# A two-layer CIN recommender tower on eight cores: w2 loaded in two lots, contractions spread over the chunk, x0 from its own copy, last layers beside the last tiles

### Which function is being tuned?

```python
def _cin_layer(x0, xk, W, b):
    out = jnp.einsum('bhd,bmd,shm->bsd', xk, x0, W) + b[None, :, None]
    return jax.nn.relu(out)
x1 = _cin_layer(e, e, W1, b1)      # W1 is 128 x 39 x 39
x2 = _cin_layer(e, x1, W2, b2)     # W2 is 128 x 128 x 39
z = jnp.concatenate([x1.sum(axis=-1), x2.sum(axis=-1)], axis=-1)
h = jnp.concatenate([z, dense_ctx], axis=1)
h = jnp.maximum(h @ W_top1 + b_top1, 0.0)
h = jnp.maximum(h @ W_top2 + b_top2, 0.0)
y = h @ W_top3
```

### What was edited?

Four things. The pieces 2 to 4 of w2 are loaded when chunk 0's gathers have landed, and the last piece is split into its high and low parts later. The seven edges of the chunks from 6 on are multiplied one tile earlier, before the gathers of that period, and contracted evenly over the chunk. x0 of the chunks from 1 on is transposed from a 39-row copy of its own (flat) instead of from fac. The dense layers are done in parts: of rows 0 to 127, 128 to 231 and 232 to 255 in layer 1, the first two beside the last tiles, and layer 2 of the first 128 rows there too. Chunk 1's edges are also moved by five to six slots, and the counts of filler matmuls change.

```diff
--- before.py
+++ after.py
...
 PIECES = 5
-EARLY_PIECES = 3
+EARLY_PIECES = 2
+FIRST_LOADS = 2
 PIECE_BANKS = NB // PIECES
...
 BLOCKS = 4
-H1_BANK = [X1, (NS - 6) % RING]
-H2_BANK = [(NS - 3) % RING, (NS - 4) % RING]
-Y_BANK = (NS - 5) % RING
+H1_BANK = [X1, X1, (NS - 4) % RING]
+H2_BANK = [X1, (NS - 5) % RING]
+Y_BANK = (NS - 6) % RING
 DUE = {}
 STEPS = 40
-NEXT_MULTIPLY_AT = [1] * KT
-NEXT_AT = [6] * KT
+NEXT_MULTIPLY_AT = [7] * KT
+NEXT_AT = [11] * KT
 TURN_X0_AT = 20
...
 PAIRS_IN = [[0, 1, 2], [3, 4], [5, 6], []]
-WARM = 13
-WARM_AT_END = 1
+WARM = 10
+WARM_AT_END = 3
+LAST_LOW_AT = 1
 HIGH_W1_AT, LOW_W1_AT = SLOT0[4], SLOT0[5]
-LAYER1_AT = [SLOT0[NT - 3] + 2, SLOT0[NT - 2] + 2]
+PARTS = [(0, MR), (MR, (NT - 3) * TR), ((NT - 3) * TR, ROWS_PER_CORE)]
+Z2_TILES, Z2_AT = [NT - 8, NT - 3], [SLOT0[NT - 6] + 8, SLOT0[NT - 1] + 6]
+FIRST_HALF_AT = SLOT0[NT - 4] - 2
+FIRST_RELU_AT = SLOT0[NT - 4] + 7
+FIRST_LAYER2_AT = [SLOT0[NT - 3], SLOT0[NT - 3] + 2]
+FIRST_SCORE_AT = SLOT0[NT - 3] + 6
+SECOND_HALF_AT = SLOT0[NT - 2] + 2
+KNOWN_AT = SLOT0[NT - 1] + 9
+KNOWN_RELU_AT = SLOT0[NT] + 2
 def plan(stage, at, arg):
...
 def order_of(q):
-    return FIRST_ORDER if q < FIRST else SPLIT_ORDER
+    return FIRST_ORDER if q < FIRST else SPLIT_ORDER if q == FIRST else SPREAD_ORDER
+SPREAD_ORDER, SPREAD_AT = [0, 2, 1, 3, 5, 4, 6], [-4, 2, 8, 13, 18, 24, 29]
+SPREAD_HIGH_AT = [-3, 17]
+SPREAD_PAIRS_IN = [[0, 1, 2], [3], [4, 5], [6]]
 for q in range(NQ - 1):
...
     else:
-        for i, some in enumerate(PAIRS_IN):
+        ahead, lists = (0, PAIRS_IN) if q + 1 == FIRST else (1, SPREAD_PAIRS_IN)
+        for i, some in enumerate(lists):
             for e in some:
-                plan("pool_multiply", TILE0[q] + i, (q + 1, e))
+                plan("pool_multiply", TILE0[q] + i - ahead, (q + 1, e))
     if q + 1 >= WHOLE:
-        for e, k in zip(HALVES, HIGH_AT):
+        for e, k in zip(HALVES, HIGH_AT if q + 1 == FIRST else SPREAD_HIGH_AT):
             plan("high_pair", at(k), (q + 1, e))
-        plan("low_pair_last", TILE0[q], (q + 1, HALVES[0]))
+        plan("low_pair_last" if q + 1 == FIRST else "low_pair_first", TILE0[q], (q + 1, HALVES[0]))
         plan("low_pair_first", TILE0[q] + 2, (q + 1, HALVES[1]))
-    ats = NEXT_AT if q == 0 else [at(k) for k in (FIRST_AT if q + 1 < FIRST else SPLIT_AT)]
+    ats = NEXT_AT if q == 0 else [at(k) for k in (FIRST_AT if q + 1 < FIRST else SPLIT_AT if q + 1 == FIRST else SPREAD_AT)]
     for e, k in zip(order_of(q + 1), ats):
         plan("contract", k, (q + 1, e))
-    turn = at(TURN_X0_AT) if q > 0 else 5
+    turn = at(TURN_X0_AT) if q > 0 else 10
     plan("turn_x0", turn, q + 1)
...
     plan("sum_x2", min(SLOT0[min(t + 3, NT + 1)] + 4, NS), t)
-for m, at in enumerate(LAYER1_AT):
-    plan("layer1_z1", at, m)
+for i, at in enumerate(Z2_AT):
+    plan("copy_z2", at, i)
+for m in range(BLOCKS):
+    plan("layer1", FIRST_HALF_AT + 2 * m, (0, m))
+    plan("layer1", SECOND_HALF_AT + 2 * m, (1, m))
+    plan("layer2", FIRST_LAYER2_AT[m // 2], m)
 EARLY_GATHERS = 12
-PER_PERIOD = [4] + [5] * 7 + [2, 2, 2, 5] * 6
+PER_PERIOD = [4] + [5] * 7 + [4, 3, 2, 2] * 6
 PACED = 8
...
         pair_low = sb("pair_low", [KR, len(HALVES), MAXC], F32R)
+        flat = sb("flat", [M, 2, MAXC])
         x0 = sb("x0", [P, NT, M])
...
         fac_in = [[sem(f"fac_in{u}_{g}") for g in range(GROUPS)] for u in range(2)]
+        flat_in = [sem(f"flat_in{u}") for u in range(2)]
         twice_set = sem("twice_set")
...
             sp.dma_start(w1t[:, :, :], w1b).then_inc(w1_in, 16)
-            for i in range(PIECES):
+            for i in range(FIRST_LOADS):
                 load_w2(i)
...
             sp.dma_start(lane0[:, 0, :], b2.rearrange("(a s) -> a s", a=1).broadcast_to([P, S])).then_inc(b2_in, 16)
+            sp.wait_ge(gathered[0], 16 * GATHERS[0])
+            for i in range(FIRST_LOADS, PIECES):
+                load_w2(i)
             for q in range(1, NQ):
...
                     load_tile(q, g)
+                sp.dma_start(flat[:, u, 0:cols(q)], fields[q - 1, 0:M, 0:cols(q)]).then_inc(flat_in[u], 16)
                 if q == 1:
...
                     sum_lanes(p - 2)
-                if p % 4 == 0 and p < NT:
+                if p % 4 == 0 and p <= PACED:
                     gather_in(p)
...
                     multiply(q, e)
-                if p % 4 and p < NT:
+                if (p % 4 or p > PACED) and p < NT:
                     gather_in(p)
...
                 act.activation(x2r[:, t % SETS, :], lanes[:, t % SETS, 0, :], ACT.Relu).then_inc(x2_set, 1)
-            def relu_h1():
-                act.wait_ge(h1_sum, 1)
-                act.activation(h1[:, 0:N1 // 2, :], ps[:, H1_BANK[0], :].rearrange("p (i b) -> p i b", i=N1 // 2),
-                               ACT.Relu).then_inc(h1_set, 1)
+            def copy_z2(i):
+                act.wait_ge(z2_sum, Z2_TILES[i])
+                rows = slice(*PARTS[i])
+                act.copy(z2t[:, rows], ps[:, Z2, rows]).then_inc(z2_set, 1)
+            def relu_h1(k):
+                act.wait_ge(h1_sum, k + 1)
+                r0, r1 = PARTS[k]
+                blocks = ps[:, H1_BANK[k], 0:N1 * (r1 - r0)].rearrange("p (i b) -> p i b", i=N1)
+                act.activation(h1[:, :, r0:r1], blocks, ACT.Relu).then_inc(h1_set, 1)
             def keep_tile(g):
...
             keep_x0(0)
-            for i in range(EARLY_PIECES, PIECES):
+            for i in range(EARLY_PIECES, PIECES - 1):
                 high_w2(i)
...
             relu_x1(0)
+            high_w2(PIECES - 1)
             for s in range(NS):
...
                     relu_x1(i)
+                for i in due("copy_z2", s):
+                    copy_z2(i)
+                if s == FIRST_RELU_AT:
+                    relu_h1(0)
+                if s == KNOWN_RELU_AT:
+                    relu_h1(1)
             for t in due("relu_x2", NS):
...
                     relu_x2(t)
-            relu_h1()
         @block.vector
         def _(dve):
...
             def copy_z2():
                 dve.wait_ge(z2_sum, NT)
-                dve.tensor_copy(z2t[:, :], ps[:, Z2, 0:ROWS_PER_CORE]).then_inc(z2_set, 1)
+                rows = slice(*PARTS[2])
+                dve.tensor_copy(z2t[:, rows], ps[:, Z2, rows]).then_inc(z2_set, 1)
             def score(k):
...
                 multiply_first(e)
-            for i in range(EARLY_PIECES, PIECES):
-                low_w2(i)
+            low_w2(EARLY_PIECES)
             split_x1(0)
             sum_x1(0)
+            for i in range(EARLY_PIECES + 1, PIECES - 1):
+                low_w2(i)
             dve.wait_ge(b2_in, 16)
...
                     add_wide(s, t, n)
+                if k == LAST_LOW_AT:
+                    low_w2(PIECES - 1)
                 if k == LOW_W1_AT:
...
                     multiply(i, e)
+                if k == FIRST_SCORE_AT:
+                    score(0)
                 for i in due("split_x1", k):
...
             copy_z2()
-            dve.wait_ge(h1_sum, 2)
-            half = ps[:, H1_BANK[1], :].rearrange("p (i b) -> p i b", i=N1 // 2)
-            dve.tensor_scalar(h1[:, N1 // 2:N1, :], half, 0.0, None, ALU.max).then_inc(h1_rest_set, 1)
-            for k in range(NM):
-                score(k)
+            dve.wait_ge(h1_sum, 3)
+            r0, r1 = PARTS[2]
+            rest = ps[:, H1_BANK[2], 0:N1 * (r1 - r0)].rearrange("p (i b) -> p i b", i=N1)
+            dve.tensor_scalar(h1[:, :, r0:r1], rest, 0.0, None, ALU.max).then_inc(h1_rest_set, 1)
+            score(1)
             copy_row()
...
                 else:
-                    pe.wait_ge(fac_in[q % 2][0], 16 * loads(q))
+                    pe.wait_ge(flat_in[q % 2], 16 * loads(q))
                 wait(pe, x0_set, q)
                 for i in range(TILES[q]):
-                    mm = pe.matmul(ps[:, Z2, X0_AT + i * M:X0_AT + (i + 1) * M], fac[:, q % 2, 0, i * P:(i + 1) * P],
-                                   ident[0:KR, 0:KR:PER], start=True, stop=True)
+                    dst = ps[:, Z2, X0_AT + i * M:X0_AT + (i + 1) * M]
+                    if q == 0:
+                        mm = pe.matmul(dst, fac[:, 0, 0, i * P:(i + 1) * P], ident[0:KR, 0:KR:PER], start=True, stop=True)
+                    else:
+                        mm = pe.transpose(dst, flat[:, q % 2, i * P:(i + 1) * P], ident[0:M, 0:M])
                 mm.then_inc(x0_turned, 1)
             def contract(q, e):
...
                 pe.wait_ge(x0_set, turns)
+                wait(pe, z2_set, sum(t >= n for n in Z2_TILES))
                 pe.matmul(ps[:, Z2, t * TR:(t + 1) * TR], x2r[:, t % SETS, :], ones[:, :], start=True,
                           stop=True).then_inc(z2_sum, 1)
-            def first_layer(m):
-                at = m % 2 * ROWS_PER_CORE
-                return ps[:, H1_BANK[m // 2], at:at + ROWS_PER_CORE]
-            def layer1_z1(m):
```

(64 more changed lines are left out.)

### What does the profiler show before the change?

The page is one execution under the profiler, slowest core; times in us unless marked ns, Lnnn a source line. Parts: engine busy times, 40 slices in busy tenths (PEclk is TensorE's granted clock), DMA queues, the critical chain, the costliest instruction groups (busy, mean ns, idle before and its releaser), DMA issues.

```text
span 343.6 us, 5045 instructions; the slowest of 8 cores (336.5 to 343.6 us)
## 1 busy us (share of the span) xinstructions
PE 325.1 (95%) x1344; PEld 239.0 (70%) x1344; DVE 287.8 (84%) x758; ACT 238.4 (69%) x843; POOL 187.9 (55%) x204
## 2 busy tenths in 40 slices
PE   8789889699799999999999999999999999999997
PEld 3378578477566687667876687668777787777755
DVE  4567999678789978998889888988899889999962
ACT  1342857566468777987787787788798779888930
POOL 6837377535553986679756975697616641111110
PEclk9999999789899999999999999999999999999998
DMA  6704313014016300500032000500040000000000
GB/s 179 236 14 78 73 25 76 5 23 144 3 25 169 120 4 2 149 18 3 1 79 90 2 2 21 146 4 2 11 151 1 4 0 0 0 3 1 0 0 2
DMA packets 13742, 16.01 MB, mean 47 GB/s; under 512 B 3940, under 2 KB 9056, under 8 KB 13713
## 3 DMA queue, kind: packets, MB, share of 16 engines
q1 hardware_dynamic: 10833, 14.99, 14.8%
q0 software_dynamic: 2880, 0.69, 2.7%
HBM read 14.40 MB, written 1.26 MB: 46 GB/s over the span
## 4 chain that ended last, share of the span: by engine, by line
PE 57%; DVE 18%; POOL 10%; ACT 6%; issue 6%; DMA 2%; DVEq 0%; POOLq 0%
PE ps L844 14%; PE ps L848 13%; PE ps L845 12%; PE ps L763 8%; DVE lanes L647 8%; DVE lanes L659 7%; ACT ps L548 5%; POOL pair L436 4%; POOL emb L418 4%; PE ps L744 2%; DMA emb<-table,rows 2%; DVE pair L572 1%; DVE z1t L600 1%; PE ps L785 1%; PE ps L795 1%
## 5 line engine op out<-in xcount | busy, mean ns | idle before, releaser
L548 ACT ACTIVATE ps<-ps,x 128x128 f32<-128x128 f32 x760 | 208.1, 363 | 74.6 <-PE ps L848 68.9
L844 PE MATMUL ps<-w2h,x1h 128*128 128x512 f32 (+1 forms) x320 | 148.1, 463 | 5.1 <-DVE lanes L659 1.7
L659 DVE TENSOR_TENSOR lanes<-ps,lanes 128x512 f32<-128x512 f32 x190 | 130.0, 684 | 16.2 <-ACT ps L548 12.1
L848 PE MATMUL ps<-w2h,x1l 128*128 128x512 f32 (+1 forms) x320 | 124.9, 390 | 0.4 <-DVE x1l L596 0.4
L845 PE MATMUL ps<-w2l,x1h 128*128 128x512 f32 (+1 forms) x320 | 124.5, 389 | 0.0
L418 POOL DMA_INDIRECT emb<-table,rows x90 | 93.0, 1033 | 38.3 <-PE ps L848 19.2
L647 DVE SCALAR_TENSOR_TENSOR lanes<-ps,x,lanes 128x128 f32<-128x128 f32 x360 | 101.4, 343 | 10.4 <-PE ps L848 7.9
L844 PEld LDWEIGHTS ps<-w2h,x1h 128*128 128x128 f32 x320 | 60.9, 190 | 35.3 <-issue 16.4
L449 POOL TENSOR_TENSOR lanes<-lanes 128x256 f32<-128x256 f32 x31 | 22.8, 734 | 91.2 <-DVE lanes L659 91.1
L845 PEld LDWEIGHTS ps<-w2l,x1h 128*128 128x128 f32 x320 | 61.0, 191 | 16.0 <-issue 8.0
L848 PEld LDWEIGHTS ps<-w2h,x1l 128*128 128x128 f32 x320 | 60.6, 189 | 13.3 <-DVE x1l L596 0.7
(11 more groups left out here) (57 smaller groups left out, 139.6 us busy)
## 6 DMA issues: line engine op xcount, KB each, us to landing
fac<-fields SPq DMA_DIRECT2D x30, 234.0 KB
w2f<-w SPq DMA_DIRECT2D x4, 512.0 KB
fac<-fields SPq DMA_DIRECT2D x15, 117.0 KB
emb<-table,rows POOLq DMA_INDIRECT x90
fields<-emb SPq DMA_DIRECT2D x18, 53.6 KB
wt1s<-wt SPq DMA_DIRECT2D x1, 512.0 KB
wt2s<-wt SPq DMA_DIRECT2D x1, 512.0 KB
w2f<-w SPq DMA_DIRECT2D x1, 448.0 KB, 7.1
```

The costliest lines, as they stand in the source:

```text
L548: act.activation(lane, lane, ACT.Copy, scale=x0[:, t, m:m + 1]).then_inc(scaled, 1)
L659: dve.tensor_tensor(own, bank(s), own, ALU.add).then_inc(added, 1)
L844: pe.matmul(dst, hi, w2h[:, w], start=True, stop=False)
L848: pe.matmul(dst, lo, w2h[:, w], start=False, stop=True).then_inc(bank_full, 1)
```

### How long did it take before?

| what | value |
|---|---|
| time, median of 3 runs | 344.36 us (344.14 to 345.1) |
| the profiled execution's own time | 345.48 us |
| its span (core 3, the slowest) | 343.6 us |
| spans of the 8 cores | 336.5 to 343.6 us |
| busy: TensorE, VectorE, ScalarE, GpSimd | 325.1, 287.8, 238.4, 187.9 us |
| chain that ended last, by engine | PE 57%, DVE 18%, POOL 10%, ACT 6%, DMA 2% |
| granted TensorE clock, 60 to 80 us | 0.83 of full speed |

### Faster or slower?

New time over old: 1.0223, so slower.

The change made the kernel slower: 353.4 us (median of 4 runs, 348.75 to 356.74) against 344.25 us (343.15 to 345.1), a ratio of 1.0223 with a 95% interval of 1.0119 to 1.0326. The run of 356.74 us fell in a slower state of the chip, and the ratio leaves it out.

The account below looks back on a forecast made before the run. It took VectorE, busy 89% in steady chunks, as pace-setter, with TensorE having little room. From 344.4 us it took off 2 (start), 3.5 (middle) and 3 (end, net), giving 335.9 us, range 331 to 341.

Parts of the forecast that it names:

- The start: Before chunk 0: with three w2 pieces held back its rows land 2 to 4 us sooner; 2 us gain taken.
- The middle: Steady chunks: products ahead of the gathers, evenly spread edges and cheaper x0 transposition gain 0.9 us in four chunks, 3.5 us.
- The end: Last tiles: some 6 us of moved TensorE work goes beside them, where VectorE leads, costing VectorE 1 us; net gain 3 us.
- The end, second half: Behind the last tile: 24 rows of layer 1, one block of layer 2, one score and turn left; 4 us less.
- The strongest rival named in the prediction: First 100 us: chunk 0's x1 waits behind late w2 pieces, starved TensorE's clock falls; costs 6 us, ends at 346; slower 0.07.

### Why was the prediction wrong?

The prediction was 335.9 us, a gain of 8.5 us; the measured time was 353.4 us, a loss of about 9. The stretches below are medians over the eight cores. They are cut at the start of ScalarE's activation of a chunk's x1 and at the start of VectorE's fold of the last tile's lanes, here the last sum.

The main cause is the fourth part of the change, the dense layers beside the last tiles, with the three filler matmuls at the end that came with it. With that part alone undone, and the other three kept, the kernel took 340.91 us, 1.1% faster than before; with it alone done, it took 355.92 us, 3.2% slower.

- The start: it was said that w2 in two lots would bring chunk 0's rows sooner and gain 2 us. This came out. The rows were there 3.1 us sooner, and the activation of chunk 0's x1 starts at 21.8 us in place of 23.7.
- The middle: it was said that spreading the edges and making their products ahead of the gathers would gain 0.9 us in each of four chunks, 3.5 us. The four steps from chunk 5's x1 to chunk 9's took 141.4 us in place of 146.5, a gain of 5.1. How much of it is the spreading and how much the cheaper transposition of x0 (0.4 us of records a chunk in place of 1.0) was not tried apart. But a cost was overlooked: chunk 5's products now stand behind four gathers and not two, TensorE waits 3.1 us for them where it waited 0.5, and the step from chunk 4 to 5 takes 3.5 us more, in part because the clock fell on six of the eight cores there. Moving two of these gathers behind the products removed that and gave it back one chunk later, where the products waited 4.66 us for the fields. With 1.6 us gained from chunk 0's x1 to chunk 4's, the work up to the last x1 came out 4.5 us ahead. That this is near the 5.5 us forecast is in part luck, as a larger gain and an overlooked cost offset each other.
- The end: it was said that 6 us of moved work would go beside the last tiles "where VectorE leads", at a cost of 1 us. This is the step that failed first. VectorE did lead, busy 34.16 of 35 us, but a leader doesn't show how far behind the next engine is. 9.6 us of records were added, not 6, and the room was about 1.5 us. That was measured with the dense layers behind the last tile and six filler matmuls, 5.2 us in all, in slots among these last tiles: they gave VectorE and ScalarE nothing to do and stretched the 46.7 us from the last x1 activation to the last sum to 50.4 us. The dense parts stretched it to 52.4 us (46.0 in the kernel before). TensorE had become the bound, at full clock, and VectorE fell to 29.70 of 35 us. The cost was 6.4 us, where 1 us was forecast. The fillers show that TensorE's time alone has this effect. They don't rule out that ScalarE's and VectorE's added instructions hold a share of the 6.4 us.
- The end, second half: it was said that less dense work behind the last tile would save 4 us. From the last sum to the end it got 5.1 us longer, from 12.0 to 17.1. Two things were missed. The diff raises the fillers from one to three and puts them, a turn and 2.6 us of layer 1 in TensorE's order ahead of the last tile's sum. Its input then waited 6.4 us on core 0 (4.7 to 8.0 over the cores), where it had waited 0.06 us before on core 3. The Trainium skill states in "PSUM — Partial Sum Buffer", section "Engine vs sequencer instructions", that matmuls start and complete in program order; the trace agrees, as the 6.4 us are made up of just these instructions. With the three fillers alone left out the end took 13.8 us. And the saving itself was 1.4 us, not 4, from 11.0 to 9.6 us behind that hand-over (core 3 before, core 0 after), because the remaining work ran at the lower clock. Layer 1's part on 24 rows, put at 1 us, took 1.92; layer 2's eight records, put at 1.8 us, took 3.77 us, 0.47 us each, where they took 0.23 us each before. The 3.68 us of layer 1 that the forecast started from came from such a stretch too: the granted clock there, in the kernel before, was 0.57.

The strongest rival named in the prediction, a late start and a low clock in the first 100 us, didn't make the loss, though the clock did fall: from 20 to 37 us it was 0.80 to 0.90 on six of the eight cores. All the same chunk 4's x1 starts at 97.4 us, against 100.9 before. Such falls may have held single cores back: the slowest core's start of chunk 9 was at 282.0 us, the median's at 276.4.

The three stretches give 6.4 + 5.1 - 4.5 = 7.0 us as medians, and the median core's whole span grew by 6.4 us (339.0 to 345.4). The measured times go by the slowest core, whose span grew by 7.9 us in the profiled executions (343.6 to 351.5). What is left to the 9.1 us, 1.2 us, lies between the profiled executions and the medians of all.

### What carries over to other kernels?

Before work is moved beside a stretch because another engine leads there, measure the room, by a dose of dummy work in those slots. The busy share doesn't tell it: with the dense layers put back behind the last tile, TensorE's overlapping records filled 34.87 of 35 us, and it still had about 1.5 us of room in 46.7. In an engine with a fixed order, the price of an instruction at the end is its whole duration if it stands ahead of the one that the end waits for, even when it is a filler meant to help; ask of each what is ready at that moment and can't pass it. And where two engines' paces lie within a few per cent of each other, as here, a few us of work moved beside the leader are enough to make the other engine the bound.

### What did the runs show of the hardware?

At the end of the changed kernel the granted clock of TensorE fell twice to the lower of its two levels, 1.2 GHz. Windows of core 0, after (the clock is the third number from the right):

```profile
323.00:326.00 3.00, 1.10 (x5) 0.78 (x6) 2.61 (x6) 1.80 (x8) 0.00 (x0) 1.00 0.02 5
326.00:330.00 4.00, 4.00 (x6) 1.29 (x5) 0.80 (x3) 0.00 (x0) 0.00 (x0) 0.58 0.00 0
330.00:334.00 4.00, 3.72 (x22) 2.85 (x21) 0.18 (x1) 0.00 (x0) 0.00 (x0) 0.93 0.00 0
334.00:340.00 6.00, 5.54 (x16) 4.19 (x16) 0.26 (x1) 0.00 (x0) 0.00 (x0) 0.50 0.00 0
```

The first fall came right behind the standstill of 2.0 us that began at 322.9 us, while the fillers ran; the clock came back to 0.93, and fell again though TensorE was busy 3.72 of the 4 us ahead. With three more fillers in that standstill the first fall was gone (1.00 from 322 to 335 us on core 0) and the second was still there in part (0.80 and 0.78 behind it). With no fillers behind the last bank the clock was low from 330 us on (0.51 and 0.50).

A standstill of 2 us is neither enough for a fall nor needed for one. All eight cores of the changed kernel stand still for 2.0 us there, and on two of them the fillers behind it still ran at the full rate (2.84 us, against 4.3 to 5.4 on the others). And in the kernel before, core 3, TensorE had no gap from 318 to 332.9 us and one of 0.52 us behind that, and the clock fell as well:

```profile
333.00:337.00 4.00, 3.52 (x9) 2.80 (x9) 0.42 (x1) 0.60 (x1) 0.00 (x0) 0.57 0.00 0
337.00:343.60 6.60, 4.30 (x21) 3.02 (x19) 1.97 (x6) 0.00 (x0) 0.00 (x0) 1.00 0.01 3
```

What the lower clock costs can be read from records of 256 columns in these two windows: 0.46 us each in the first (3.68 us for 8) and 0.23 us each in the second (3.62 us for 16). "TensorE: Matmul & The Clock Gate" of the Trainium skill, section "What's actually happening", says that the rate follows how busy the engine has been recently; the first fall on core 0, gone when the 2.0 us were filled, agrees with it. What brought the second one, and the one of the kernel before, wasn't tried and stays open.
